# Two rows per token: one added by its gather, one gathered plainly and added by VectorE, and the padding stores later in their queue

**Trace summary.** The page is one execution under the profiler, slowest core; times in us unless marked ns, Lnnn a source line. Parts: engine busy times, 40 slices in busy tenths (PEclk is TensorE's granted clock), DMA queues, the critical chain, the costliest instruction groups (busy, mean ns, idle before and its releaser), DMA issues.

```text
span 875.7 us, 17207 instructions
## 1 busy us (share of the span) xinstructions
PE 807.5 (92%) x4730; PEld 376.7 (43%) x4762; DVE 593.9 (68%) x1233; ACT 426.7 (49%) x632; POOL 243.6 (28%) x411
## 2 busy tenths in 40 slices
PE   6999699999999999999999999789899799999970
PEld 3645334444444444444444444235454444444430
DVE  4669878888888888888888888317777444111553
ACT  0322255766576757675767576654343222323330
POOL 3334222122212221222122212213343300006664
PEclk9999979999999999999999999999999799999995
DMA  9545230232022202320223110026566465448997
GB/s 337 179 111 136 86 76 21 35 54 52 18 35 52 51 19 34 52 51 19 33 52 51 21 31 1 26 108 203 185 252 213 138 199 162 129 141 197 283 270 163
DMA packets 54487, 93.69 MB, mean 107 GB/s; under 512 B 9137, under 2 KB 20913, under 8 KB 54449
## 3 DMA queue, kind: packets, MB, share of 16 engines
q1 hardware_dynamic: 41664, 66.23, 29.1%
q0 software_dynamic: 7168, 16.78, 8.2%
q10 hardware_dynamic: 5616, 10.23, 3.1%
HBM read 57.95 MB, written 32.77 MB: 104 GB/s over the span
## 4 chain that ended last, share of the span: by engine, by line
PE 76%; DVE 9%; DMA 5%; issue 4%; ACT 2%; POOL 1%; DVEq 1%; SPq 0%; ACTq 0%; POOLq 0%
PE ot L1351 16%; PE sm L1312 15%; PE st L1335 15%; PE st L1479 11%; PE st L1284 6%; PE sm L1310 3%; PE st L1411 3%; DMA experts_out<-early 2%; DMA early<-experts_out,pos_all 2%; PE sm L1323 2%; PE ot L1284 1%; PE st L1471 1%; PE ot L1295 1%; DVE stat L1031 1%; DVE z L1046 1%
## 5 line engine op out<-in xcount | busy, mean ns | idle before, releaser
L974 DVE TENSOR_REDUCE pmax<-sm 128x1 f32<-128x512 f32 (+3 forms) x432 | 268.4, 665 | 53.1 <-PE sm L1312 52.6
L799 ACT ACTIVATE arena<-st 128x1024 f32<-128x1024 f32 (+2 forms) x288 | 240.1, 881 | 89.3 <-PE st L1335 84.1
L1312 PE MATMUL sm<-k_ring,arena 96*128 96x512 bf16 (+3 forms) x768 | 207.2, 330 | 2.1 <-issue 0.3
L1335 PE MATMUL st<-arena,k_ring 99*128 99x512 bf16 (+3 forms) x768 | 184.8, 330 | 8.7 <-ACT arena L799 6.1
L1479 PE MATMUL st<-arena,early 128*128 x312 | 143.9, 605 | 3.8 <-ACT early L894 2.2
L1351 PE MATMUL ot<-arena,v_ring 128*32 128x512 f32 (+2 forms) x1152 | 128.2, 537 | 1.7 <-ACT o_sb L791 1.7
L685 POOL TENSOR_SCALAR_AFFINE_SELECT arena<-arena 128x512 f32<-128x512 f32 x96 | 60.5, 638 | 233.5 <-ACT arena L799 233.4
L972 DVE TENSOR_REDUCE nmax<-sm 128x1 f32<-128x384 f32 (+3 forms) x176 | 101.7, 635 | 8.1 <-PE sm L1312 5.2
L1312 PEld LDWEIGHTS sm<-k_ring,arena 96*128 96x128 bf16 x768 | 72.8, 98 | 75.0 <-DVE pmax L974 29.8
L1335 PEld LDWEIGHTS st<-arena,k_ring 99*128 99x128 bf16 x768 | 64.0, 98 | 74.1 <-issue 26.1
L799 ACT ACTIVATE early<-st 128x256 f32<-128x256 f32 (+1 forms) x96 | 55.8, 605 | 72.5 <-PE st L1335 72.5
(11 more groups left out here) (169 smaller groups left out, 720.6 us busy)
## 6 DMA issues: line engine op xcount, KB each, us to landing
attn<-routed SPq DMA_DIRECT2D x39, 256.0 KB, 3.1
experts_out<-early ACTq DMA_DIRECT2D x39, 256.0 KB, 3.5
arena<-we SPq DMA_DIRECT2D x8, 1024.0 KB, 7.3
arena<-q_parts SPq DMA_DIRECT2D x16, 384.0 KB, 4.6
attn<-xT SPq DMA_DIRECT2D x4, 1024.0 KB, 11.1
arena<-q_parts SPq DMA_DIRECT2D x16, 256.0 KB, 4.4
x_res<-x SPq DMA_DIRECT2D x16, 256.0 KB, 3.3
q_parts<-early SPq DMA_DIRECT2D x24, 128.0 KB, 2.1
```

The costliest lines, as they stand in the source:

```text
L799: nc.scalar.activation(probs_at[s % NPROB][:, 2 * hp:2 * hp + 2, 0:w], st[:, 2 * hp:2 * hp + 2, 0:w], ACT.Exp, scale=SCALE).then_inc(exp_d ...
L974: return nc.vector.tensor_reduce(dst, src, AX.X, ALU.max)
L1312: ins = nc.tensor.matmul(sm[:, par, col:col + w], q_ring[0:ROWS, r, q_col(h, qt * P):q_col(h, qt * P) + P], k_ring[0:ROWS, r, k0:k0 + w], ...
L1335: ins = nc.tensor.matmul(st[:, h, 0:CH - c0], k_ring[0:MROW + 3, r, kb * P:(kb + 1) * P], q_ring[0:MROW + 3, r, q_col(h, half * CH) + c0:q ...
```

**Old kernel.**

| what | value |
|---|---|
| median of 3 runs | 878.97 us (876.13 to 880.77) |
| profiled execution, its own time | 877.44 us |
| its span in the profile | 875.7 us |
| TensorE matmul busy | 807.5 us (92%) |
| VectorE busy | 593.9 us (68%) |
| ScalarE busy | 426.7 us (49%) |
| GpSimd busy | 243.6 us (28%) |
| gathers (L736) | 32, 50.0 us busy, 1564 ns each |
| DMA queue of the gathers, 790 to 876 us | 8.39 MB, 57.6% of 16 engines |
| SyncE's DMA queue, same stretch | 6.95 MB, 23.2% |
| ACT's DMA queue, same stretch | 4.46 MB, 13.9% |

**Reference program.**

```python
def _L0_ffn_ref(x, W_gate, b_gate, W_e, b_e):
    logits = x @ W_gate + b_gate
    _, top_idx = jax.lax.top_k(logits, 2)
    y_all = jax.nn.relu(jnp.einsum('bsd,edh->bseh', x, W_e) + b_e)
    y = jnp.take_along_axis(y_all, top_idx[..., None], axis=2)
    return y.mean(axis=2)
x = _layernorm(x + attention(x))
x = _layernorm(x + _L0_ffn_ref(x, W_gate, b_gate, W_e, b_e))
```

**Modification.** The padding stores move from behind the loads of tiles 2 to 5 to behind the loads of tiles 4 to 7. For token tiles 0 to 13 the first of the two rows is gathered with addition as before, and the second is gathered without addition into one of four buffers (`got`), from where DVE adds it; for token tiles 14 and 15 both rows go into buffers, and DVE makes two additions. No gather waits for the other of its token tile any more; one that fills a buffer waits until the addition from four buffers earlier has been made. GpSimd issues both gathers of a token tile one behind the other. The combines inside DVE's loop begin one tile earlier, with the bias of tile 27, so that twelve of the sixteen are inside it.

```diff
--- before.py
+++ after.py
@@ -62,7 +62,8 @@
 NCL = len(BOUND)
 SEGS = NCL * E
 DONE_BY = [2 * many + E - 1 for many in BOUND]
-XB, YB = 4, 4
+XB, YB, GOT = 4, 4, 4
+TWICE = BOUND[-2]
 NT = T // P
 REG = T + P
 VW = 32
@@ -215,8 +216,13 @@
 ROPE, ROPE_REST = rope_plan()
 
 
-COMBINE_AT = [DONE_BY[0] + 5 + t for t in range(TILES - DONE_BY[0] - 5)]
+COMBINE_AT = [DONE_BY[0] + 4 + t for t in range(TILES - DONE_BY[0] - 4)]
 INSIDE = len(COMBINE_AT)
+
+
+def got_use(t, k):
+
+    return t + k - 1 if t < TWICE else 2 * t - TWICE + k
 
 
 def bank(k):
@@ -262,6 +268,7 @@
         y_b = early[:, 10240:11264].rearrange("p (b n) -> p b n", b=2)
         y_r = early[:, 11264:12288].rearrange("p (b n) -> p b n", b=2)
         be_sb = attn[:, 0:E * D]
+        got = attn[:, 6144:8192].rearrange("p (b n) -> p b n", b=GOT)
         y_out = [early[:, 8192:8704], early[:, 8704:9216], attn[:, 8192:8704], attn[:, 8704:9216]]
         k_ring = sb("k_ring", [P, RING, S], BF16)
         v_ring = sb("v_ring", [P, RING, QT * VW], F32)
@@ -414,7 +421,9 @@
         pos_kept = sem("pos_kept")
         cnt_kept = sem("cnt_kept")
         seen_kept = sem("seen_kept")
-        summed = [sem(f"summed{t}") for t in range(NT)]
+        first_rows = [sem(f"first_rows{t}") for t in range(NT)]
+        second_rows = [sem(f"second_rows{t}") for t in range(NT)]
+        got_added = sem("got_added")
         y_done = sem("y_done")
         y_stored = [sem(f"y_stored{p}") for p in range(YB)]
 
@@ -579,11 +588,11 @@
                 sp.wait_ge(sent[par], 16 * QT)
             for k in range(AHEAD):
                 load_tile(k, k % XB)
-                if k == 2:
+                if k == 4:
                     sp.wait_ge(padtab_ready, 1)
-                if 2 <= k < 6:
-                    pad_region(2 * k - 4)
-                    pad_region(2 * k - 3)
+                if 4 <= k < 8:
+                    pad_region(2 * k - 8)
+                    pad_region(2 * k - 7)
             sp.wait_ge(tab_ready, 2)
             sp.wait_ge(padded, 16 * E)
             for par in range(2):
@@ -729,13 +738,17 @@
             send_rows(NT - 1, 1)
 
 
-            def add_rows(t, k, done):
-                if k:
-                    pool.wait_ge(summed[t], 16)
+            def add_rows(t, done):
+                pool.indirect_dma_start(x1_all[:, t * D:(t + 1) * D], None, experts_out[0:done * P, :],
+                                        bass.IndirectOffsetOnAxis(ap=pos_all[:, t, 0:1], axis=0),
+                                        compute_op=ALU.add).then_inc(first_rows[t], 16)
+
+            def get_rows(t, k, done, rows):
+                if got_use(t, k) >= GOT:
+                    pool.wait_ge(got_added, got_use(t, k) - GOT + 1)
                     settle()
-                pool.indirect_dma_start(x1_all[:, t * D:(t + 1) * D], None, experts_out[0:done * P, :],
-                                        bass.IndirectOffsetOnAxis(ap=pos_all[:, t, k:k + 1], axis=0),
-                                        compute_op=ALU.add).then_inc(summed[t], 16)
+                pool.indirect_dma_start(got[:, got_use(t, k) % GOT], None, experts_out[0:done * P, :],
+                                        bass.IndirectOffsetOnAxis(ap=pos_all[:, t, k:k + 1], axis=0)).then_inc(rows[t], 16)
 
             def experts_sent(tiles):
                 for par in range(2):
@@ -744,14 +757,15 @@
 
             pool.wait_ge(x1_kept, NT + 2)
             pool.wait_ge(pos_kept, 1)
-            first, lag = 0, 3
+            first = 0
             for last, done in zip(BOUND, DONE_BY):
                 experts_sent(done)
-                for t in range(first, last + lag):
-                    if t < last:
-                        add_rows(t, 0, done)
-                    if t - lag >= first:
-                        add_rows(t - lag, 1, done)
+                for t in range(first, last):
+                    if t < TWICE:
+                        add_rows(t, done)
+                    else:
+                        get_rows(t, 0, done, first_rows)
+                    get_rows(t, 1, done, second_rows)
                 first = last
 
 
@@ -1236,7 +1250,14 @@
 
             def measure(t):
                 nonlocal own
-                dve.wait_ge(summed[t], 32)
+                row = x1_all[:, t * D:(t + 1) * D]
+                dve.wait_ge(first_rows[t], 16)
+                if t >= TWICE:
+                    nc.vector.tensor_tensor(row, row, got[:, got_use(t, 0) % GOT], ALU.add).then_inc(got_added, 1)
+                    dve.wait_ge(got_added, got_use(t, 0) + 1)
+                dve.wait_ge(second_rows[t], 16)
+                nc.vector.tensor_tensor(row, row, got[:, got_use(t, 1) % GOT], ALU.add).then_inc(got_added, 1)
+                dve.wait_ge(got_added, got_use(t, 1) + 1)
                 moments(t + NT, t % 2, x1_all[:, t * D:(t + 1) * D], own)
                 own += 1
 
```

**Forecast.** It took TensorE's pace in the expert stage and a chain of gathers at the end as bounds; 4.8 - 2.7 + 3.9 = 6.0 us, 7 us with queue relief, gave 872 us from 878.97 us, 8 in 10 between 866.5 and 877 us.

**Outcome.**

| | before | after |
|---|---|---|
| median (6 runs each) | 879.43 us (876.13 to 880.77) | 873.57 us (871.80 to 874.25) |
| profiled execution, its own time | 877.44 us | 873.55 us |
| span | 875.7 us | 871.8 us |
| VectorE busy | 593.9 us | 605.7 us |
| GpSimd busy | 243.6 us | 233.4 us |

A forecast was written before the change was run, and what follows sets the result against it.

The forecast's parts named there:

- Padding behind tile 4's load: Start of the expert stage: tile 3 is there in time, saving 2.4 + 0.6 + 1.8, about 4.8 us, all on the path.
- The loop, with one more addition on DVE: Tile 27's to tile 38's bias: 4.3 us cycles, 47.3 us against TensorE's 42.6 us; net loss about 2.7 us.
- lighter queues: Expert loop: 18 of 32 gathers no longer accumulate, returning about 2 us of stalls near 845 us.
- The end: Last class's gathers to the finish: unchained starts, sooner landing and earlier reach, less one 0.75 us addition, save about 3.9 us.
- Starting four gathers: Last class's four gathers: following each other every 1.85 us, they take 5.55 us instead of 8.61 us, 3.1 us saved.
- GpSimd reached the last four gathers: At the end: GpSimd reaches the last class's four gathers up to 0.5 us sooner.
- a plain gather should land about 1 us sooner: At the end: a gather without addition lands about 1 us sooner; the last one before landed after 4.80 us.
- The forecast slower outcome: Loop: DVE waits for gathers awaiting its buffers; cycle 5.2 us, 14.6 us lost, about 883 us; chance of slower 0.06.
- The further 1 us for relief of the queues: Whole kernel: some further relief of the queues raises the summed saving from 6.0 us to 7 us.

**Why the prediction was nearly right, and its terms less so.**

872 us was forecast, 866.5 to 877 us as the range; 873.57 us was measured. The kernel became faster for two reasons. Tile 3's rows no longer wait behind the padding: 3.2 us, as 879.68 us became 876.46 us with that alone. And the last four gathers no longer wait for each other: the first and the fourth of them start 3.85 us apart instead of 8.61 us, and the stretch behind the last bias addition is 4.9 us shorter. About 1 us went back in the loop in between. By the medians all that the gathers' change brings, loop and end together, is 876.46 - 873.57 = 2.9 us. The three terms:

**Padding behind tile 4's load.** Forecast: 4.8 us, since TensorE's wait for tile 3's rows (2.4 us), a gap (0.6 us) and a slow product (5.39 us instead of 3.60 us) would all go. Measured: with the padding moved alone the kernel took 876.46 us beside 879.68 us, 3.2 us less; put back alone into the changed kernel it took 876.35 us instead of 873.57 us. Between the first and the fourth expert product the two profiles with early padding have 18.23 and 18.69 us, the six with late padding 14.95 to 15.60 us. Most of that scatter is the first product, 4.95 to 5.79 us by the moment at which TensorE's clock rises, with either place of the padding; from the second product to the fourth it is 12.88 and 12.95 us against 9.47 to 9.49 us, so the padding's place is worth 3.4 to 3.5 us there. The mechanism was right and the gain does reach the end. The term was mis-sized, because the sum assumed that nothing else ends close behind the wait taken away. A chain that the old wait had hidden does: DVE builds tables from 698.71 us on before it adds tile 0's bias at 701.79 us, ScalarE's copy of tile 2 stands behind tile 0's relu, and the third product now waits 1.47 us for the copy, in all six profiles 1.47 to 1.48 us. That a shorter chain would give these back was not tried. The slow product did go, to 3.69 us. The forecast took it away without saying why it was slow: the granted clock had fallen to 0.50 behind the idle 2.37 and 0.65 us, and it does not fall behind the new wait of 1.47 us.

**The loop, with one more addition on DVE.** Forecast: a cycle from one bias addition to the next of 4.3 us (3.55 us, called the shortest before, and 0.75 us), 47.3 us for eleven, 2 us returned by lighter queues, and 2.7 us lost on balance. Measured: 46.7 us, 1.2 us lost. That DVE becomes the pace is shown: with the addition cut to one column, and all its waits kept, the eleven cycles took 42.25 us and the kernel 868.92 us. The mean cycle of 4.25 us is near the forecast 4.3 us partly by luck. A cycle of 3.46 us stood beside the 3.55 us before the change; afterwards single cycles were as short as 3.84 us, and the mean contains idle times of 0.3 to 1.1 us before the bias addition, of which the kernel before has the like. The larger miss is the kernel before: its stalls in this stretch were undervalued with 2 us, as it took 45.5 us where TensorE alone needs 42.6 us, 2.9 us more, though DVE had no such addition. With the second rows accumulated again and chained for the first fourteen token tiles, the loop showed waits for DMA instead, ScalarE 7.4 us for its stores and GpSimd 7.4 us for its own gathers, took 46.9 us, and the kernel 874.47 us. So the change exchanged one limit for another at nearly the same price: stores landed sooner (after 4.4 us instead of 6.6 us in the median) and no gather waited for another, and DVE's addition took the time. How much of the relief is the plain form and how much the missing chain was not separated in the loop. Over all profiles the loop with chained accumulating gathers took 45.4 to 46.9 us (three kernels), with DVE's addition 46.7 to 47.9 us (four), so that the 1.2 us is about as large as the scatter within each kind.

**The end.** Forecast: 3.9 us saved. Measured: 4.9 us, from 23.83 us to 18.93 us between the last bias addition and the end. By the profiles this is the largest part of the outcome, and most of it is the chain taken out of the last four gathers: with only these accumulating and chained again, the stretch took 22.74 us, and with the padding and only these changed 20.43 us. Each is one execution; by the medians those two kernels stand at 875.04 and 874.47 us, 1.5 us above the changed kernel and 2.0 us below the one with only the padding moved; in both cases the intervals overlap. The steps came out differently. Starting four gathers took 3.85 us instead of 8.61 us, 4.8 us saved where 3.1 us were forecast, since a plain gather keeps GpSimd about 0.97 us and not 1.54 us, so that they follow each other every 1.28 us and not every 1.85 us. With one accumulating and one plain gather per tile, unchained, the stretch took 20.36 us, 2.4 us less than the 22.74 us with the chain and 1.4 us more than with four plain ones. GpSimd reached the last four gathers 1.35 us sooner instead of 0.5 us: before, it was still issuing tile 13's gather from 855.67 us on; after, it stood idle from 849 us and only the last store's landing held it. The step that failed outright is "a plain gather should land about 1 us sooner", for which the forecast gave no number: the last plain one landed 5.05 us after its start, close behind three others, and the last accumulating one before after 4.80 us, with its tile's first already landed. From the landing on, the end took about 1.0 us more with DVE's addition (5.7 instead of 4.8 us), where 0.75 us were forecast.

The forecast slower outcome, that DVE would wait for gathers which wait for its buffers, did not occur: GpSimd waited for buffers (1.45 to 1.77 us, four times between 806 and 822 us), but no bias addition or statistic inside the loop waited for a gather.

Together, by the changed kernel's profile: 2.7 - 1.2 + 4.9 = 6.4 us, beside 5.9 us by the medians. The padding's term was 2.1 us too high, those of the loop and of the end 1.5 and 1.0 us too low: that the total came so close is luck, errors of opposite sign that cancelled. The further 1 us for relief of the queues, which took the forecast from 6.0 to 7 us, has no measured counterpart of its own.

**What to carry to other kernels.**

Before booking a removed wait in full, look for the chain that ends next behind it: follow what the other engines did while it lasted, as it may have hidden them (here 1.47 us of a removed 4.8 us came back). Look at the granted clock too, since part of a wait's price can be the slow matmuls behind it. Where a program lets one gather with addition wait for another into the same tile, and nothing covers the landings, as at this kernel's end, a second buffer and one addition on an idle VectorE are cheaper; inside a loop that VectorE nearly paces, the same addition costs most of its time (0.40 us of 0.53 us per cycle here). So such a change is worth weighing stage by stage: the plain form where the end is a chain of landings, and in the loop only if VectorE has more slack per cycle than the addition takes.

**What the runs showed that was not expected.**

- The packet count and the queue time of a plain gather were clearly smaller, 80 against 144 packets and 0.56 of the time for the same bytes; its landing was not at every place. In the changed kernel it was 5.4 us in the median beside 6.7 us for the accumulating ones under full queues, but at the quiet end 5.05 us against 4.80 us.
- A plain indirect gather kept GpSimd 0.98 us, an accumulating one 1.55 us (medians of 18 and 14).
- Between the end of DVE's normalisation and the next bias addition lie 0.3 to 1.1 us in ten of the changed kernel's eleven cycles (mean 0.73 us) in which DVE waits for nothing that the profile shows. The program reads the tile's expert number from SBUF into a register there (line 1246). The chain that ended last has 0.19 to 0.81 us in each cycle on DVE's sequencer at that line, 4.9 us in the eleven. That the read is the cause was not tried. As an estimate from these idle times, 0.3 us in each of the ten cycles would bring the mean to about 3.9 us, TensorE's pace.
